# A two-layer graph kernel: another chain ahead of the first products, first units in another order, masks handed over tile by tile

## Chip, cores and metric

One core of one Trainium2 chip runs the whole kernel. The metric is the device time of one launch in microseconds (us): 1239.66 is the median of three runs of the kernel before (1238.9 to 1239.78).

## What is computed

`x` is 8192 x 128 in float32, `adj` 8192 x 8192 in int32 (0 or 1 here, about 8 ones in a row). Both layers normalise `x`, cut it at zero, mix rows by `adj` and add the result to `x`.

```python
h = jnp.maximum(_layernorm(x, axis=-1), 0.0)
x = x + _L0_gnn_ref(h, adj, L0_gnn_a)
h = jnp.maximum(_layernorm(x, axis=-1), 0.0)
x = x + _L1_gnn_ref(h, adj, L1_gnn_w1, L1_gnn_w2, L1_gnn_w3, L1_gnn_bias)
# first layer
h1 = h @ a[:d]
h2 = h @ a[d:]
e = jax.nn.leaky_relu(h1 + h2.T, negative_slope=0.01)
attention = jax.nn.softmax(jnp.where(adj > 0, e, NEG_BIG), axis=1)
return attention @ h
# second layer: o1 for adj == 1, o2 for adj == 2, o3 for adj == 3
return o1 + o2 + o3 + bias
```

## The kernel before

**The first layer in factors.** exp(leaky_relu(h1 + h2)) is written as a number of the source row times the larger of two other numbers, one of the target row and one of the source row. So a mask tile, 128 sources by 1024 targets, is one Vector instruction: `rise` (the row of the targets, spread over the partitions) against a scalar of the source (`ranks`), the larger of the two, times the byte of `adj`. Its result is a float32 whose two halves are read as two fp16 numbers, a high and a low part. TensorE multiplies these with the fp16 values of the 128 sources (`ef`, again a high part, the "head", and a low part, the "tail"): high x head, high x tail and low x head, three matmuls of 129 columns for each 128 targets.

**Units.** The targets are cut into 8 blocks of 1024 (`i`), the sources into 64 tiles. A unit is two source tiles against one block; 32 units make a block, 256 the layer. `UNITS` is their order, `n` counts them. Unit n has 2 mask instructions and 48 matmuls. The order of each engine is written out by hand in four parallel programs; semaphores tie them.

- GpSimd (POOL, `load`) fetches unit n of `adj` from HBM and narrows it to a byte on the way. It has 36 places (`KEPT`) and keeps at most 12 loads in flight (`FLIGHT`): load n is issued when load n-12 has landed.
- SyncE (SP) writes each unit that the second layer needs again to a scratch in HBM. Ahead of unit 0 it waits for the scores in row form (`rowed`) and writes them to HBM too.
- VectorE (DVE, `masks(n)`) writes the two tiles of unit n into one of `MASKS` = 3 buffers. It waits for the load and, from n = 3, for `masks_used`, which TensorE raises once after the whole of unit n-3.
- TensorE (PE, `weigh(n)`) waits for both tiles of unit n (`masks_ready`), then runs its 48 matmuls.
- Between them stand other pieces of Vector work. `value_tails(q)` makes the tails of part q of the values (parts of 2, 2, 4, 8, 8 ... tiles) from what ScalarE has weighted. `weights_back` stands after unit 1, the copy of the scores as a row after unit 2, `least_score` after unit 3. `finish(i-1)`, 21 small instructions, closes block i-1, after the fifth unit of block 1 and after the third unit of each later block.
- In blocks 1 to 7 TensorE also does part of the second layer with bytes still at hand (`add_near`, "direct" units).

**The prologue.** Vector takes mean and variance of 9 pieces of `x`; ScalarE subtracts and cuts (`eased`). The two scores of 16 chunks of four tiles come by two ways: Vector's `dot` for the six chunks in `BY_DVE`, TensorE's transpose, ScalarE's copy (`transfer`, three chunks late) and TensorE's product for the ten others, which Vector then reads (`take`). Then one chain of short steps: `hc` (scores times 1/std), the largest per partition (`most`), a transpose on TensorE, the largest of that row (`rowmax`), a product with a row of ones on TensorE to spread it (`spread`), a copy (`top0`), two differences (`off`, `srise`), three exponentials on ScalarE, a split into two fp16 (`lifted`, `head`, `pair`), a transpose of the first block's numbers on TensorE (`risen`), ScalarE's copy of it to SBUF (`rise_out`), the first mask in two halves. `busy(k)` are filler matmuls between these steps.

**The end.** The second layer runs over `LOADS` in two halves s = 1 and s = 0. Vector's `check_again` looks at each re-read block for values other than 0 and 1. At the close of each half, eight chunks pass one by one through TensorE (product, `moved`), Vector (scale, `go`), TensorE (transpose `flip`, which waits for `go`), Vector (add, `summed`) and ScalarE's output DMA (`stored`). In half 1 Vector has 14 checks ahead of its first chunk. The ScalarE program of the block ends with a wait until all output has landed; then come the barrier of the five engines, a read of the flag `bad` by each, and a branch over the general path.

The weights for the mean of all rows (`backs`) go with four tiny matmuls per unit, from unit 1 on.

## Time and profile before

| what | us |
|---|---|
| median of three runs | 1239.66 |
| the profiled execution, its own time | 1238.48 |
| its span, first to last instruction | 1236.9 |
| TensorE busy | 1205.5 |
| TensorE idle (span less busy) | 31.4 |
| VectorE busy | 909.2 |
| ScalarE busy | 166.1 |

The profile's page gives for each engine the busy time, the load of every fortieth of the span, the chain of waits that ended last, and groups of equal instructions. The trace behind it can be asked for a stretch: what ran, how long, and what ended the idle time before it.

### The profile page before, as it was taken

What the parts mean: (1) busy time and instruction counts of PE and PEld (TensorE: products, weight loads), DVE (VectorE), ACT (ScalarE), POOL (GpSimd) and SP (SyncE); (2) the same over time, 40 slices, a digit from 0 to 9 for tenths busy, and PEclk for the clock granted to TensorE, in tenths of its full rate; (3) what the DMA queues carried; (4) which work ended last, traced back from release to release, by engine and by line L of the source; (5) the groups of instructions that cost most, each with busy time, mean ns of one, the idle gap of its engine ahead of it and who ended that gap; (6) DMA issues with size and microseconds to landing.
All of it is one profiled execution on the core that took longest, in us unless ns stands there. A gap on an engine that the chain in (4) does not pass through costs nothing.

```text
span 1236.9 us, 33861 instructions
## 1 busy us (share of the span) xinstructions
PE 1205.5 (97%) x14866; PEld 957.2 (77%) x14866; DVE 909.2 (74%) x1281; ACT 166.1 (13%) x562; POOL 145.0 (12%) x271
## 2 busy tenths in 40 slices
PE   6899999999999999999999999999999999999997
PEld 5799999989989988888888888888788545444443
DVE  9899998897897888778877777778676563563332
ACT  7490030020021002002100110001100100000000
POOL 3211111111111111111111111100000000000000
PEclk9999999999999999999999999999999999999999
DMA  9999999999999999999999999831100664954402
GB/s 190 117 179 166 177 174 174 177 184 175 166 185 154 150 156 155 149 137 158 143 134 126 151 128 106 75 43 36 37 36 2 233 244 132 376 190 146 177 18 70
DMA packets 105864, 177.07 MB, mean 143 GB/s; under 512 B 8608, under 2 KB 41568, under 8 KB 105712
## 3 DMA queue, kind: packets, MB, share of 16 engines
q0 software_dynamic: 38944, 75.06, 56.2%
q1 hardware_dynamic: 39520, 79.74, 18.9%
q10 hardware_dynamic: 27248, 20.06, 5.4%
q8 instruction: 119, 1.95, 0.6%
q14 instruction: 33, 0.27, 0.1%
HBM read 326.31 MB, written 49.84 MB: 304 GB/s over the span
## 4 chain that ended last, share of the span: by engine, by line
PE 77%; DVE 2%; issue 0%; ACT 0%; DVEq 0%
PE fp_bank L1519 19%; PE fp_bank L1491 15%; PE fp_bank L1460 14%; PE fp_bank L1464 14%; PE fp_bank L1462 14%; DVE fp_seen L1149 1%; PE fp_bank L1509 1%; PE fp_bank L1545 1%; PE fp_bank L1501 0%; DVE fp_both L1129 0%; DVE fp_ef L1424 0%; DVE fp_xin L1176 0%; ACT fp_values L947 0%; DVE fp_ef L1429 0%; DVEq L1148 0%
## 5 line engine op out<-in xcount | busy, mean ns | idle before, releaser
L1129 DVE SCALAR_TENSOR_TENSOR fp_both<-fp_rise,fp_pair,fp_a 128x1024 f32<-128x1024 f32 x511 | 629.7, 1282 | 159.1 <-issue 158.6
L1460 PE MATMUL fp_bank<-fp_ef,fp_both 128*128 128x129 f16 x4096 | 704.3, 220 | 8.5 <-DVE fp_both L1129 5.6
L1464 PE MATMUL fp_bank<-fp_ef,fp_both 128*128 128x129 f16 x4096 | 704.3, 220 | 0.0
L1462 PE MATMUL fp_bank<-fp_ef,fp_both 128*128 128x129 f16 x4096 | 704.3, 220 | 0.0
L1460 PEld LDWEIGHTS fp_bank<-fp_ef,fp_both 128*128 128x128 f16 x4096 | 400.8, 98 | 23.4 <-issue 9.9
L1462 PEld LDWEIGHTS fp_bank<-fp_ef,fp_both 128*128 128x128 f16 x4096 | 400.7, 98 | 13.2
L1464 PEld LDWEIGHTS fp_bank<-fp_ef,fp_both 128*128 128x128 f16 x4096 | 400.8, 98 | 0.0
L1066 POOL DMA_DIRECT2D fp_a<-in_adjG x256 | 135.4, 532 | 670.5 <-DMA fp_a<-in_adjG 329.6
L1491 PE MATMUL fp_bank<-fp_a,fp_values 128*128 128x512 fp8e4 x896 | 211.7, 379 | 0.0
L1519 PE MATMUL fp_bank<-fp_a,fp_values 128*128 128x512 fp8e4 x832 | 183.2, 379 | 0.0
L1519 PEld LDWEIGHTS fp_bank<-fp_a,fp_values 128*128 128x128 f16 x832 | 81.4, 98 | 94.3
L1491 PEld LDWEIGHTS fp_bank<-fp_a,fp_values 128*128 128x128 f16 x896 | 83.2, 98 | 79.3
L1149 DVE SCALAR_TENSOR_TENSOR fp_seen<-fp_a,fp_seen 128x1024 int32<-128x1024 int32 x52 | 63.7, 1224 | 49.2 <-DMA fp_a<-a_scratch 47.4
L1138 DVE SCALAR_TENSOR_TENSOR fp_seen<-fp_a,fp_seen 128x512 int32<-128x512 int32 x112 | 76.9, 686 | 0.0
L1519 PE MATMUL fp_bank<-fp_both,fp_values 128*128 128x512 fp8e4 x320 | 72.3, 379 | 0.0
L906 ACT ACTIVATE fp_part<-fp_bank,fp_bcol,fp_unscale 128x512 f32<-128x512 f32 x14 | 10.1, 774 | 381.7 <-PE fp_bank L1491 381.7
L1519 PEld LDWEIGHTS fp_bank<-fp_both,fp_values 128*128 128x128 f16 x320 | 31.3, 98 | 37.8
L1149 DVE SCALAR_TENSOR_TENSOR fp_seen<-fp_both,fp_seen 128x1024 int32<-128x1024 int32 x20 | 24.5, 1225 | 21.8 <-DMA fp_both<-a_scratch 21.0
L912 ACT ACTIVATE fp_tmp<-fp_xin 128x128 f32<-128x128 f32 x56 | 16.5, 296 | 123.1 <-DVE fp_xin L1176 123.1
L1424 DVE SCALAR_TENSOR_TENSOR fp_ef<-fp_bank,fp_unscale,fp_a 128x512 f32<-128x512 f32 x14 | 10.4, 750 | 30.7 <-PE fp_bank L1519 30.7
L1090 POOL DMA_DIRECT2D fp_ef<-x_scratch x2 | 3.4, 1704 | 239.0 <-DMA x_scratch<-fp_xin 165.0
L931 ACT ACTIVATE fp_tmp<-fp_xin,fp_shift,fp_rstd 128x128 f32<-128x128 f32 x64 | 25.5, 481 | 28.7 <-DVE fp_shift L1199 28.7
(125 smaller groups left out, 433.3 us busy)
## 6 DMA issues: line engine op xcount, KB each, us to landing
fp_a<-in_adjG POOLq DMA_DIRECT2D x256, 256.0 KB, 36.0
a_scratch<-fp_a SPq DMA_DIRECT2D x144, 256.0 KB, 25.8
fp_a<-a_scratch SPq DMA_DIRECT2D x52, 512.0 KB, 6.0
fp_both<-a_scratch SPq DMA_DIRECT2D x20, 512.0 KB, 6.6
fp_xin<-in_x ACTq DMA_DIRECT2D x8, 512.0 KB, 27.3
x_scratch<-fp_xin ACTq DMA_DIRECT2D x8, 512.0 KB, 26.6
fp_ef<-x_scratch POOLq DMA_DIRECT2D x2, 2048.0 KB, 18.9
out<-fp_ef ACTq DMA_DIRECT2D x16, 256.0 KB, 2.3
```

The lines of the kernel that those rows point to most:

```text
L912: nc.scalar.activation(tmp[:, t, :], xin[:, t, :], ACT.Copy, accum_out=total[:, t:t + 1]).then_inc(added, 1)
L931: nc.scalar.activation(tmp[:, t, :], xin[:, t, :], ACT.Relu, bias=shift[:, t:t + 1], scale=rstd[:, t:t + 1]).then_inc(normed, 1)
L1066: pool.dma_start(a8[:, n % KEPT, :].bitcast(U8), adjG[i * NG + p // 2, :, p % 2 * 2:p % 2 * 2 + 2, :].rearrange("p t w -> p (t w)")).then_ ...
L1129: nc.vector.scalar_tensor_tensor(out=both[:, n % MASKS, jj, :, :].rearrange("p w k -> p (w k)").bitcast(F32), in0=rise[:, i % 2, :], scala ...
L1138: nc.vector.scalar_tensor_tensor(out=seen[:, 0:UNIT // 4], in0=a8[:, n % KEPT, :].bitcast(I32), scalar=OTHER_BITS, in1=seen[:, 0:UNIT // 4 ...
L1149: nc.vector.scalar_tensor_tensor(out=seen[:, :], in0=again[f % SLOTS][:, i % H, :, :].rearrange("p j w -> p (j w)") .bitcast(I32), scalar= ...
L1460: nc.tensor.matmul(acc(i, t), hi, ef[:, j, 0, :], start=fresh, stop=False, skip_group_check=True)
L1462: nc.tensor.matmul(acc(i, t), hi, ef[:, j, 1, :], start=False, stop=False, skip_group_check=True)
L1464: last = nc.tensor.matmul(acc(i, t), lo, ef[:, j, 0, :], start=False, stop=False, skip_group_check=True)
L1491: last = nc.tensor.matmul(near(half), vw[:, j, k, :], a8[:, n % KEPT, at:at + 512], start=(first and jj == 0 and k == 0), stop=False, skip ...
L1509: last = nc.tensor.matmul(side(i, k)[:, q * P:(q + 1) * P], hT[:, k, q * P:(q + 1) * P], wt[:, :], start=True, stop=True)
L1519: last = nc.tensor.matmul(chunk(c), vw[:, g * GT + jj, k2, :], again[f % SLOTS][:, k, jj, half * 512:(half + 1) * 512], start=(fresh and j ...
```

## The change

It has five parts.

1. **Scores.** Vector's chunks become 3, 6, 9, 12, 14, 15; TensorE's last is now 13. `stats` and `dot` are reordered; the last `dot` comes after the `take`s of all but the last run. ScalarE's copies follow a table (`COPY_AFTER`) instead of "three chunks late", and ScalarE also writes the column of std.
2. **The chain.** The scores of the sources are kept negated (`nh2`). The least per partition is spread over 128 columns as it is transposed, so that one reduction gives every partition the same number (`bottom0`): `rowmax`, `spread` and the `top0` copy go. One difference (`away0`) and two exponentials take the place of two and three. The first tile's mask reads the transposed row in PSUM; ScalarE's copy to SBUF follows later, once the mask has read it. The fillers become 6, 4, 2.
3. **First units.** In units 0 to 2 TensorE runs high x head and low x head of a tile first and all its high x tail after; it waits for heads and tails apart. `value_tails` 0, 1, 2 stand between the two tiles of units 0, 1, 2. The row copy moves from unit 2 to unit 5, `weights_back` from unit 1 to unit 6, the small matmuls of the mean from units 1 to 31 to units 8 to 31. SP writes units 0 to 4 to scratch without waiting for the row. ScalarE asks for the next block's row after all values, not after part 3.
4. **Handover.** `masks_used` is raised after each source tile; Vector waits tile by tile, and TensorE starts on the first tile of a unit when that one is ready. It holds in all 256 units.
5. **The end.** The four checks of the last load of half 1 move in between its chunks (chunks 1, 3, 5, 7). The wait for the last output goes from the end of ScalarE's program to the very end of the kernel, behind barrier, flag and branch.

```diff
-BY_DVE = (3, 5, 7, 9, 12, 15)
+BY_DVE = (3, 6, 9, 12, 14, 15)
...
-PE_RUNS = [(0, 2), (4, 4), (6, 6), (8, 8), (10, 11), (13, 13), (14, 14)]
+PE_RUNS = [(0, 2), (4, 5), (7, 8), (10, 11), (13, 13)]
...
-COPY_LAG = 3
+COPY_AFTER = {1: 0, 2: 1, 3: 2, 6: 4, 7: 5, 9: 7, 10: 8, 12: 10, 13: 11, 15: 13}
...
-BUSY = (3, 1, 6, 2)
+BUSY = (6, 4, 2)
...
@@ SyncE
-                    if n == 0:
+                    if n == ROW_AT:
                         sp.wait_ge(rowed, 2)
                         sp.dma_start(rise_row, row[:, :]).then_inc(rowed_out, 16)
...
@@ ScalarE
-                nc.scalar.activation(src[:, :], off[:, :], ACT.Exp).then_inc(exped, 1)
-                nc.scalar.activation(grown[:, 1, :], off[:, :], ACT.Exp, scale=SLOPE - 1.0).then_inc(exped, 1)
-                act.wait_ge(bounded, 2)
-                nc.scalar.activation(grown[:, 0, :], srise[:, :], ACT.Exp, scale=1.0 - SLOPE).then_inc(exped, 1)
+                nc.scalar.activation(grown[:, :, :], away0[:, :, :], ACT.Exp, scale=1.0 - SLOPE).then_inc(exped, 1)
+                nc.scalar.activation(src[:, :], away0[:, 1, :], ACT.Exp, scale=-1.0).then_inc(exped, 1)
                 weigh_values(0)
                 for k in range(2):
                     act.wait_ge(risen, k + 1)
+                    act.wait_ge(masks_ready if k else half_ready, 1)
...
-                act.wait_ge(stored, 2 * NCK * 16)
...
@@ VectorE, masks(n)
-                    if n >= MASKS:
-                        dve.wait_ge(masks_used, n - MASKS + 1)
...
+                        if n >= MASKS:
+                            dve.wait_ge(masks_used, 2 * (n - MASKS) + jj + 1)
...
-                                    in0=rise[:, 0, at], scalar=ranks[:, 1, j:j + 1], in1=a8[:, 0, at].bitcast(U8),
+                                    in0=rise[:, 0, at] if jj else bank[:, 4 + k, :], scalar=ranks[:, 1, j:j + 1],
...
+                        if n < 3 and jj == 0:
+                            value_tails(n)
...
@@ VectorE, prologue
-                nc.vector.tensor_tensor(hc[:, :, :], raw[:, :, :], rstd0[:, :].unsqueeze(1).to_broadcast([P, 2, NT]),
-                                        ALU.mult).then_inc(ended0, 1)
+                nc.vector.scalar_tensor_tensor(out=nh2, in0=raw[:, 1, :], scalar=-1.0, in1=rstd0[:, :],
+                                               op0=ALU.mult, op1=ALU.mult).then_inc(ended0, 1)
...
-                nc.vector.reduce_max(rowmax[:, :], bank[0:1, 6, 0:P], AX).then_inc(ended0, 1)
-                dve.wait_ge(spread, 1)
-                nc.vector.tensor_copy(top0[:, :], bank[:, 7, 0:1]).then_inc(topped0, 1)
+                nc.vector.tensor_reduce(bottom0[:, :], bank[:, 6, 0:P], AX, ALU.min).then_inc(topped0, 1)
...
@@ VectorE, last chunks
                         if c:
+                            if s and c % 2:
+                                check_again(NG // 2 - 1, c // 2, c // 2 + 1)
...
@@ TensorE, weigh(n)
-                    if n:
-                        pe.wait_ge(masks_ready, 2 * (n + 1))
-                    else:
-                        pe.wait_ge(half_ready, 1)
...
+                        if n < 3:
+                            pe.wait_ge(headed, j + 1)
+                        if n:
+                            pe.wait_ge(masks_ready, 2 * n + jj + 1)
+                        pe.sem_inc(pe_step, 1)
...
+                        if n < 3:
+                            pe.wait_ge(tailed, n + 1)
+                            for t in range(TB):
+                                hi = both[:, n % MASKS, jj, t * P:(t + 1) * P, 1]
+                                last = nc.tensor.matmul(acc(i, t), hi, ef[:, j, 1, :], start=False, stop=False,
+                                                        skip_group_check=True)
+                        if jj == 0:
+                            last.then_inc(masks_used, 1)
...
@@ end of the kernel
+        nc.scalar.wait_ge(stored, 2 * len(CHUNKS) * 16)
```

Where instructions stand, as the built programs have them. First VectorE from the reciprocal of std to the split into fp16, before (`fp_raw<-fp_bank` are the `take`s; the 16 rows of the last `dot` stand just ahead):

```order
L1322 RECIPROCAL fp_rstd<-fp_std 128x64 [waits fp_rooted0]
L1323 COPY fp_values<-fp_std 128x64
L1262 COPY fp_raw<-fp_bank 128x2x12 [waits fp_scored]
L1333 TENSOR_TENSOR fp_hc<-fp_raw,fp_rstd 128x128 [waits fp_inverted0,fp_taken,fp_dotted]
L1336 TENSOR_REDUCE fp_most<-fp_hc 128x1 [waits fp_ended0]
L1338 TENSOR_REDUCE fp_rowmax<-fp_bank 1x1 [waits fp_crossed]
L1340 COPY fp_top<-fp_bank 128x1 [waits fp_spread]
L1342 TENSOR_SCALAR fp_off<-fp_hc,fp_top 128x64 [waits fp_topped0]
L1344 TENSOR_SCALAR fp_srise<-fp_hc,fp_top 128x64
L1347 SCALAR_TENSOR_TENSOR fp_srcs<-fp_src,fp_rstd 128x64 [waits fp_columned,fp_exped]
L1350 TENSOR_SCALAR fp_lifted<-fp_grown 128x128 [waits fp_exped]
```

and now (the `dot` of chunk 15 stands between the second and the third of these rows):

```order
L1313 RECIPROCAL fp_rstd<-fp_std 128x64 [waits fp_rooted0]
L1254 COPY fp_raw<-fp_bank 128x2x12 [waits fp_scored]
L1324 SCALAR_TENSOR_TENSOR fp_hc<-fp_raw,fp_rstd 128x64 [waits fp_inverted0,fp_taken,fp_dotted]
L1327 TENSOR_REDUCE fp_least<-fp_hc 128x1 [waits fp_ended0]
L1328 TENSOR_TENSOR fp_hc<-fp_raw,fp_rstd 128x64
L1330 TENSOR_REDUCE fp_ends<-fp_wt 128x1 [waits fp_w_in]
L1332 TENSOR_REDUCE fp_bottom<-fp_bank 128x1 [waits fp_crossed]
L1335 TENSOR_SCALAR fp_away<-fp_hc,fp_bottom 128x128 [waits fp_ended0,fp_topped0]
L1337 TENSOR_SCALAR fp_wneg<-fp_wt 128x128
L1339 TENSOR_SCALAR fp_lifted<-fp_grown 128x128 [waits fp_exped]
```

The wait for `spread` is gone, the wait for ScalarE (`exped`) stands once ahead of `lifted`, and `srcs` has moved behind the split. Second, VectorE in the first units, now (`fp_both` are masks, `fp_ef<-fp_values,fp_ef` tails of 2, 2, 4 and 8 tiles):

```order
L1123 SCALAR_TENSOR_TENSOR fp_both<-fp_bank,fp_pair,fp_a 128x512 [waits fp_paired,fp_adj_in0,fp_risen]
L1123 SCALAR_TENSOR_TENSOR fp_both<-fp_bank,fp_pair,fp_a 128x512 [waits fp_risen]
L1273 TENSOR_TENSOR fp_ef<-fp_values,fp_ef 128x2x129 [waits fp_weighted]
L1123 SCALAR_TENSOR_TENSOR fp_both<-fp_rise,fp_pair,fp_a 128x512 [waits fp_rise_out] x2
L1131 SCALAR_TENSOR_TENSOR fp_both<-fp_rise,fp_pair,fp_a 128x1024 [waits fp_adj_in1]
L1273 TENSOR_TENSOR fp_ef<-fp_values,fp_ef 128x2x129 [waits fp_weighted]
L1131 SCALAR_TENSOR_TENSOR fp_both<-fp_rise,fp_pair,fp_a 128x1024
L1131 SCALAR_TENSOR_TENSOR fp_both<-fp_rise,fp_pair,fp_a 128x1024 [waits fp_adj_in2]
L1273 TENSOR_TENSOR fp_ef<-fp_values,fp_ef 128x4x129 [waits fp_weighted]
L1131 SCALAR_TENSOR_TENSOR fp_both<-fp_rise,fp_pair,fp_a 128x1024
L1273 TENSOR_TENSOR fp_ef<-fp_values,fp_ef 128x8x129 [waits fp_weighted]
L1131 SCALAR_TENSOR_TENSOR fp_both<-fp_rise,fp_pair,fp_a 128x1024 [waits fp_adj_in3,fp_masks_used]
```

Before, the first mask waited for ScalarE's copy, and three instructions for the weights back stood behind the third of the tails. Third, VectorE at the close of half 1, now; before, the rows `fp_seen<-fp_both` stood as four together ahead of the first `fp_moved`:

```order
L1153 SCALAR_TENSOR_TENSOR fp_seen<-fp_a,fp_seen 128x1024 [waits fp_summed_up] x3
L1413 SCALAR_TENSOR_TENSOR fp_ef<-fp_bank,fp_unscale,fp_a 128x512 [waits fp_moved,fp_rows_in,fp_part_in]
L1413 SCALAR_TENSOR_TENSOR fp_ef<-fp_bank,fp_unscale,fp_a 128x512 [waits fp_moved]
L1153 SCALAR_TENSOR_TENSOR fp_seen<-fp_both,fp_seen 128x1024 [waits fp_summed_up,fp_a8_in3]
L1420 TENSOR_TENSOR fp_ef<-fp_bank,fp_ef 128x512 [waits fp_flipped]
L1413 SCALAR_TENSOR_TENSOR fp_ef<-fp_bank,fp_unscale,fp_a 128x512 [waits fp_moved]
```

So the chunk's own instruction (L1413) no longer stands behind them.

## Rows read from the trace of the kernel before

**Rows 1.** The page: head and first line of part 1.

```profile
span 1236.9 us, 33861 instructions
...
PE 1205.5 (97%) x14866; PEld 957.2 (77%) x14866; DVE 909.2 (74%) x1281; ACT 166.1 (13%) x562; POOL 145.0 (12%) x271
```

**Rows 2.** Stretches: us, busy time of each engine, clock, DMA share, GB/s.

```profile
44.00:75.00 31.00, 25.91 (x451) 24.94 (x450) 28.85 (x32) 22.48 (x75) 5.29 (x10) 1.00 1.06 155
75.00:150.00 75.00, 75.00 (x1380) 74.99 (x1378) 72.74 (x73) 15.07 (x52) 13.86 (x25) 1.00 1.06 170
150.00:400.00 250.00, 246.61 (x3885) 228.88 (x3882) 216.05 (x245) 37.94 (x141) 38.80 (x75) 1.00 1.06 174
400.00:965.00 565.00, 565.00 (x7750) 476.18 (x7748) 433.01 (x484) 54.41 (x195) 67.62 (x128) 1.00 0.78 106
1060.00:1200.00 140.00, 140.00 (x650) 63.52 (x649) 56.31 (x49) 0.00 (x0) 0.36 (x1) 1.00 0.49 177
```

**Rows 3.** Timeline, end of the prologue: start, length, engine, line, what [idle before].

```profile
36.35 0.56 DVE L1262 COPY fp_raw<-fp_bank 128x24 f32<-128x24 f32 x6 [0.94 <-PE fp_bank L1571]
...
38.06 0.17 DVE L1262 COPY fp_raw<-fp_bank 128x8 f32<-128x8 f32 x1 [1.15 <-PE fp_bank L1571]
...
38.40 0.29 DVE L1333 TENSOR_TENSOR fp_hc<-fp_raw,fp_rstd 128x128 f32<-128x128 f32 x1 [0.17 <-DVE fp_raw L1262]
...
39.57 0.28 DVE L1338 TENSOR_REDUCE fp_rowmax<-fp_bank 1x1 f32<-1x128 f32 x1 [0.63 <-PE fp_bank L1576]
...
40.72 0.25 DVE L1342 TENSOR_SCALAR fp_off<-fp_hc,fp_top 128x64 f32<-128x64 f32 x1
...
41.59 0.23 DVE L1350 TENSOR_SCALAR fp_lifted<-fp_grown 128x128 f32<-128x128 f32 x1
...
43.98 1.09 ACT L1017 ACTIVATE fp_rise<-fp_bank 128x512 f32<-128x512 f32 x2 [1.15 <-PE fp_bank L1586]
```

**Rows 4.** The same timeline, first mask and first product.

```profile
44.61 1.42 DVE L1124 SCALAR_TENSOR_TENSOR fp_both<-fp_rise,fp_pair,fp_a 128x512 f32<-128x512 f32 x2 [0.67 <-ACT fp_rise L1017]
44.95 0.41 ACT L953 ACTIVATE fp_ef<-fp_values,fp_srcs 128x129 f16<-128x129 f32 x1
45.25 0.40 ACT L955 ACTIVATE fp_values<-fp_values,fp_srcs 128x129 f32<-128x129 f32 x1
...
45.47 0.22 PE L1460 MATMUL fp_bank<-fp_ef,fp_both 128*128 128x129 f16 x1 [0.54 <-issue]
```

**Rows 5.** Vector's tails of eight tiles, units 2 and 6.

```profile
53.83 1.23 DVE L1281 TENSOR_TENSOR fp_ef<-fp_values,fp_ef 128x1032 f16<-128x1032 f32 x1
66.63 1.24 DVE L1281 TENSOR_TENSOR fp_ef<-fp_values,fp_ef 128x1032 f16<-128x1032 f32 x1 [1.44 <-ACT fp_values L955]
```

**Rows 6.** Around unit 99: masks of unit 98 with what follows, product of unit 99.

```profile
344.91 2.48 DVE L1129 SCALAR_TENSOR_TENSOR fp_both<-fp_rise,fp_pair,fp_a 128x1024 f32<-128x1024 f32 x2 [1.97 <-issue]
...
355.44 0.22 PE L1460 MATMUL fp_bank<-fp_ef,fp_both 128*128 128x129 f16 x1 [0.78 <-DVE fp_both L1129]
```

**Rows 7.** Loads of `adj` by line, of 21:45, of 0:300.2, of 297:300.4 us.

```profile
L1066 POOL DMA_DIRECT2D fp_a<-in_adjG x10: 528/528/533, 21.6 to 44.0; - x10
...
L1066 POOL DMA_DIRECT2D fp_a<-in_adjG x99: 528/528/638, 14.1 to 299.8; - x99
...
DMA to landing us min/median/max: 39.0/39.1/39.2
```

**Rows 8.** Timeline, close of half 1.

```profile
1015.13 5.00 DVE L1149 SCALAR_TENSOR_TENSOR fp_seen<-fp_both,fp_seen 128x1024 int32<-128x1024 int32 x4
...
1020.05 1.40 DVE L1424 SCALAR_TENSOR_TENSOR fp_ef<-fp_bank,fp_unscale,fp_a 128x512 f32<-128x512 f32 x2
...
1020.85 0.66 PE L1545 MATMUL fp_bank<-top_ident,fp_ef 128*128 128x128 f32 x4 [2.67 <-DVE fp_ef L1424]
```

**Rows 9.** The last output DMA, by line.

```profile
L1049 ACTq DMA_DIRECT2D out<-fp_ef x1: 378/378/378, 1229.7 to 1229.7; - x1
DMA to landing us min/median/max: 2.4/2.4/2.4
```

More of the change, by code:

```diff
@@ L32 @@
 DE = 136
+ROW_AT, BACK_AT, MEAN_AT = 5, 6, 8
 CH = 4
@@ L1145, in check_again @@
                     done = CHECKED_TO[f] - len(each)
-                    for at, i in enumerate(each):
+                    for at, i in list(enumerate(each))[first:last]:
                         if done + at:
@@ L1409, in _ @@
                     for f, (half, g, each) in enumerate(LOADS):
-                        if half == s and f > 3:
+                        if half == s and f > 3 and not (s == 1 and g == NG - 1):
                             check_again(f)
@@ L1575, in _ @@
                 pe.wait_ge(ended0, 2)
-                nc.tensor.transpose(bank[0:1, 6, 0:P], most[:, :], ident[:, :]).then_inc(crossed, 1)
+                nc.tensor.transpose(bank[:, 6, 0:P], least[:, 0:1].to_broadcast([P, P]), ident[:, :]).then_inc(crossed, 1)
                 busy(BUSY[1], 0)
-                pe.wait_ge(ended0, 3)
-                pe.wait_ge(wide_one, 1)
-                nc.tensor.matmul(bank[:, 7, 0:1], ones[:, :], rowmax[:, :], start=True, stop=True).then_inc(spread, 1)
-                busy(BUSY[2], 0)
                 pe.wait_ge(paired, 4)
```

149 lines of the change are left out of this document (70 added, 79 removed).

## Prediction

> **What bounds the kernel now.** I read the page first. TensorE is busy for 1205.5 of 1236.9 us and no other engine comes near [rows 1], so time can be won only where TensorE stands still, and there are 31.4 us of that. The sums by stretch say where [rows 2]: from 75 to 150, 400 to 965 and 1060 to 1200 us it has no idle time at all. From 44 to 75 us it lacks 5.1 us (31.00 less 25.91) and from 150 to 400 us 3.4 us (250.00 less 246.61). The rest lies ahead of the first product at 45.47 us [rows 4], in one stop of 2.67 us near 1020 us [rows 8], and at the very end: the last output DMA is issued at 1229.7 us [rows 9], and the span goes on for 7.2 us.
>
> The last thing to read is the stream of loads. From 44 to 400 us the DMA share is 1.06 [rows 2]: the queues are full. A unit cannot be masked before it has landed, however early the engines are.
>
> **1. The start of the product stream.** (a) Scores. Vector pauses 0.94 us ahead of the `take`s and 1.15 us ahead of the last one [rows 3], since TensorE's last chunk comes late. It still does six `dot`s, but the last now stands between the `take`s and fills these pauses: 2.1 us. Two of seven `take`s go, at 0.09 us each (0.56 us for six [rows 3]), and the copy of std goes to ScalarE: 0.3 more. So `nh2` starts at 36.0 us where `hc` started at 38.40 [rows 3], 2.4 us sooner. TensorE's last chunk is 13, not 14, so its product is done in time. (b) `rowmax`, `spread` and `top0` took from 39.57 to 40.72 us [rows 3]; one reduction of about 0.3 us replaces them: 0.8 us. (c) Differences and exponentials took from 40.72 to 41.59 us [rows 3]; one difference and one exponential, each of 128 numbers, take about 0.65: 0.2 us. (d) The first mask no longer waits for ScalarE's copy, 43.98 to 44.61 us [rows 3, 4]: 0.6 us. Reading PSUM costs it nothing by a near row: 1.40 us for two instructions of 512 numbers from PSUM, 1.42 from SBUF [rows 8, 4]. Sum 4.0 us: first product at 41.5 us. Lower bound 3.0: the six fillers ahead of the transpose may hold it up, or the `dot`s may wait for ScalarE. Upper bound 4.6.
>
> **2. The rest of the first block.** The work of TensorE is the same; only its stops count. With tails apart and tiles handed over singly, units 0 to 2 run with stops of 0.2 to 0.3 us. Then a new late one shows: ScalarE. It weights a tile in two steps of 0.30 us [rows 4] and starts on the third tile once the copy of the row is out, about 42.7 us. Fourteen tiles take 8.3 us, so the tails of part 3 cannot start before 51.0; 1.2 us for them [rows 5] and 1.4 for the mask put unit 3 at 53.6 us. In the trace Vector made the same tails at 53.83 us [rows 5], so 2.8 us are kept there, and more than 1 us comes on top because neither the row copy nor the weights back stand in that place now and unit 3 starts on one tile. `weights_back` and the tails at unit 6 then cost one stop of 1 us. The stop of 1.44 us for weighted values at 66.63 us [rows 5] goes, since ScalarE no longer waits for the row to reach HBM. In sum the stops of this stretch shrink little, from about 4.5 us (5.1 less what lies ahead of the first product [rows 2, 4]) to about 4.1. At the end of block 0 TensorE is ahead by 4.4 us (between 3.0 and 5.5).
>
> **3. Handover by tile.** The 3.4 us from 150 to 400 us [rows 2] are stops where `finish` holds Vector for 5 us and TensorE has used up its masks. Now Vector can refill half a buffer 1.3 us sooner (24 matmuls at 0.054 us, 75.00 over 1380 [rows 2]), and TensorE can start on a first tile 1.2 us, half of the 2.48 of two masks [rows 6], before the second is there. Together that is 2.5 us for each stop, and the `finish`es of three blocks share the 3.4 us, so I take all of it as gone: 7.8 us ahead. The added waits and increments I cost at nothing: from 75 to 150 us some 26 units end with one of each and TensorE shows no idle time [rows 2].
>
> **4. The loads take part of it back.** Load 98 is the ninety-ninth issued, at 299.8 us, and lands 39.05 us later [rows 7]: 338.9 us. Its first mask starts at 344.91 us [rows 6], so there are 6 us to spare, and the kernel is to run 7.8 us earlier. Behind masks 98 stands the `finish` of block 2, and only then mask 99. From the first mask 98 to the first product of unit 99 it is 10.53 us in the trace (344.91 to 355.44) [rows 6]; handed over by tile it is 1.20 less, 9.33. So unit 99 cannot start before 348.2 us, 7.2 us ahead of the 355.44 of before. That holds if the loads keep their times, and they should: their pace is the queues', whose bytes don't change. After unit 99 TensorE finds its masks ready again. So 7.2 us stay of steps 1 to 3, and this holds even if step 1 or 2 brings 0.6 us less. If loads came 1 us earlier, all 7.8 would stay.
>
> **5. Close of half 1.** Vector's four checks take 5.00 us from 1015.13, the chunk's own instruction comes at 1020.05, and TensorE waits 2.67 us for it [rows 8]. With the checks behind it the instruction starts at 1015.1, and TensorE needs it at 1018.2 (1020.85 less 2.67). Each check then adds 1.25 us to a round of 16 products at 0.215 us (140.00 us over 650 [rows 2]), in which Vector works 1.4 us. The load that waits for these checks goes out 2 us later; behind it lie several microseconds of products. 2.7 us, with 0 as lower bound.
>
> **6. The end.** The last output DMA is issued at 1229.7, takes 0.38 us and lands 2.4 us after its start [rows 9]; until then, 1232.1, ScalarE holds back the barrier. Now it reaches the barrier at 1230.1 us. The 4.8 us from landing to span end (barrier, flag, branch) run unchanged, and the landing is hidden in them: 2.0 us. Bounds 0 and 2.3.
>
> **Sum.** 7.2 + 2.7 + 2.0 = 11.9 us. Against the profiled execution's own 1238.48 us that is 1226.6; it lies 1.2 us below the median, so the forecast for the median is 1239.66 less 11.9, or 1227.8 us.
>
> **Rivals.**
>
> *The loads are no bound* (12%). SP's first five stores go out 20 us earlier, when the queues carried loads alone, and ScalarE's transfers shift too; if loads come 1 us or more earlier, unit 99 is free: 7.8 + 2.7 + 2.0 = 12.5, 1227.2 us; with step 1 at its upper bound 1226.6. Against it: share 1.06, no room [rows 2].
>
> *The loads come later* (15%). The same stores compete with early loads. Up to 44.0 us a load goes out every 2.49 us (21.6 to 44.0, ten of them), later every 3.32 (299.8 less 44.0 over 77) [rows 7]; that prices a store at 0.8 us, five at 4. If load 98 comes up to 4 us later, 3.2 us stay instead of 7.2: 7.9 in all, 1231.8 us. Against it: the same bytes have passed long before unit 98, only in another order.
>
> *The end does not shrink* (9%). If the branch or the last wait itself ends the span no earlier, 9.9 us: 1229.8. For it: nothing in the rows shows what the final 4.8 us need.
>
> *Handing over costs TensorE time* (4%, the slower side). Place: the end of each first tile, in all 256 units, where an increment and a wait are added. Were each of the two a pause of one matmul's pitch, 0.054 us, they would cost 27.6 us, and 27.6 less 11.9 is 15.7 us slower: 1255.4. It decides from 46 ns each (11.9 us over 256). Against it: step 3's row with no idle time over 26 such boundaries.
>
> The Trainium skill, in "TensorE: Matmul & The Clock Gate" under "The cost: per-tile semaphore tail", says that increments on matmuls serialise at about 26 ns each and advises one on the last matmul only, which speaks against this change. By that estimate 256 more would take 6.7 us and leave 1234.5 us, a case that I give 5%. Its figures are for tiles that end together; here 24 matmuls lie between two increments, and the row from 75 to 150 us does not agree with it.
>
> **Chances.** Forecast 55%, and with the cases above 100%. The range from 1225.0 to 1233.0 us takes in the loads' two cases, the end that does not shrink, and step 5 at nothing (1230.5). It leaves out the cost of the handover. A change under 0.2%, 2.5 us, could hardly be told from none; so slower is the handover case, 4%, with same at 3% for a handover near 46 ns, and faster 93%.
>
> **What would show it.** First product near 41.5 us; units 0 to 2 without long stops; unit 3 near 53.6 us after a wait for weighted values. No stop of over 0.5 us at the close of block 0. Vector waiting for loads for the first time, between units 74 and 114, and a stop of under 1 us ahead of unit 99 at 348 us. No stop for `go` at the close of half 1. Some 5 us between the issue of the last output DMA and span end. If the first matmul of a second tile follows with a pitch over 0.06 us, or if TensorE stops between 400 and 965 us, I am wrong on the handover; if load 98 lands elsewhere than at 339 us, on the loads.

## The result and the profile after

| | before | changed |
|---|---|---|
| median, us | 1239.74 (5 runs, 1238.9 to 1241.81) | 1233.49 (5 runs, 1231.2 to 1235.43) |
| profiled execution, own time | 1238.48 | 1231.20 |
| its span | 1236.9 | 1226.4 |
| own time less span | 1.6 | 4.8 |

The ratio is 0.9947, with a 95% interval from 0.9931 to 0.9962: 6.2 us faster, where 11.9 were forecast, and 0.5 us above the top of the range. Two things stand out already. In the profiled executions the span fell by 10.5 us and the time by only 7.3. And the profiled execution was the fastest of the five.

The head and first lines of the page of the changed kernel answer to [rows 1]; below them stands its chain that ended last, which had no DMA in it before:

```profile
span 1226.4 us, 34627 instructions
...
PE 1204.1 (98%) x14864; PEld 956.2 (78%) x14864; DVE 918.1 (75%) x1277; ACT 166.4 (14%) x562; POOL 146.3 (12%) x270
...
q8 instruction: 121, 1.98, 0.6%
...
PE 71%; DMA 27%; DVE 1%; issue 0%; SPq 0%; POOL 0%; POOLq 0%; DVEq 0%
DMA fp_a<-in_adjG 23%; PE fp_bank L1518 20%; PE fp_bank L1490 14%; PE fp_bank L1450 12%; PE fp_bank L1453 12%; PE fp_bank L1455 12%; DMA a_scratch<-fp_a 3%; PE fp_bank L1508 1%; DMA fp_values<-in_x 1%; PE fp_bank L1544 1%; PE fp_bank L1500 0%; SPq L853 0%; DVE fp_both L1131 0%; DVE fp_xin L1175 0%; DVE fp_xin L1180 0%
```

The same stretches as in [rows 2], 5 us earlier (columns as there):

```profile
40.00:70.00 30.00, 26.14 (x439) 24.69 (x438) 28.22 (x31) 29.81 (x100) 5.76 (x11) 1.00 1.07 132
70.00:145.00 75.00, 75.00 (x1396) 74.99 (x1394) 74.21 (x80) 8.11 (x28) 14.95 (x24) 1.00 1.06 175
145.00:395.00 250.00, 247.26 (x3887) 229.27 (x3885) 217.86 (x241) 37.93 (x141) 39.67 (x75) 1.00 1.06 171
395.00:960.00 565.00, 565.00 (x7753) 476.02 (x7752) 440.51 (x483) 55.12 (x196) 68.20 (x129) 1.00 0.78 107
```

From 145 to 395 us TensorE still lacks 2.7 us (250.00 less 247.26) where 3.4 were to go; from 70 to 145 and from 395 to 960 us it has no idle time, and behind that it waits once more, for 0.4 us, near the end. The timeline at the places of the forecast's steps (start, length, engine, line, what, [idle before]), to be read against [rows 3, 4, 5, 6]:

```profile
35.73 0.23 DVE L1324 SCALAR_TENSOR_TENSOR fp_hc<-fp_raw,fp_rstd 128x64 f32<-128x64 f32 x1 [0.18 <-DVE fp_raw L1254]
...
37.77 0.23 DVE L1339 TENSOR_SCALAR fp_lifted<-fp_grown 128x128 f32<-128x128 f32 x1 [0.24 <-ACT fp_grown L1012]
...
39.48 1.41 DVE L1123 SCALAR_TENSOR_TENSOR fp_both<-fp_bank,fp_pair,fp_a 128x512 f32<-128x512 f32 x2 [0.30 <-PE fp_bank L1581]
...
40.29 0.23 PE L1450 MATMUL fp_bank<-fp_ef,fp_both 128*128 128x129 f16 x1
...
49.99 1.24 DVE L1273 TENSOR_TENSOR fp_ef<-fp_values,fp_ef 128x1032 f16<-128x1032 f32 x1 [1.71 <-ACT fp_values L958]
...
340.37 2.48 DVE L1131 SCALAR_TENSOR_TENSOR fp_both<-fp_rise,fp_pair,fp_a 128x1024 f32<-128x1024 f32 x2 [0.46 <-DMA fp_a<-in_adjG]
...
349.70 0.22 PE L1450 MATMUL fp_bank<-fp_ef,fp_both 128*128 128x129 f16 x1 [1.18 <-DVE fp_both L1131]
```

`nh2` starts at 35.73 us (forecast 36.0), the first mask reads PSUM at the same 0.7 us for 512 numbers, and the first product starts at 40.29. The last two rows are the first mask of unit 98, for which VectorE stood ready and waited for the load, and the first product of unit 99, 9.33 us later. That wait is new, and it is not one unit's. Vector's waits from 150 to 400 us (what was waited for: us in total, times, longest):

```profile
DVE fp_both L1131 <- DMA fp_a<-in_adjG: 26.7, 40, 1.5
DVE fp_both L1131 <- PE fp_bank L1455: 4.2, 7, 0.8
```

Before, no mask waited for a load there: each started at least 4.2 us behind its landing. The loads of `adj` of the first 305.3 us, and load 98 alone with its landing, answer to [rows 7]:

```profile
L1066 POOL DMA_DIRECT2D fp_a<-in_adjG x99: 528/528/636, 14.1 to 305.1; - x99
...
L1066 POOL DMA_DIRECT2D fp_a<-in_adjG x1: 528/528/528, 305.1 to 305.1; - x1
...
DMA to landing us min/median/max: 35.1/35.1/35.1
```

Load 98 lands at 340.2 us, 1.3 later than forecast. Close of half 1, against [rows 8], VectorE and then TensorE:

```profile
1009.20 0.75 DVE L1413 SCALAR_TENSOR_TENSOR fp_ef<-fp_bank,fp_unscale,fp_a 128x512 f32<-128x512 f32 x1
1012.48 0.75 DVE L1413 SCALAR_TENSOR_TENSOR fp_ef<-fp_bank,fp_unscale,fp_a 128x512 f32<-128x512 f32 x1 [2.53 <-PE fp_bank L1518]
1013.14 1.22 DVE L1153 SCALAR_TENSOR_TENSOR fp_seen<-fp_both,fp_seen 128x1024 int32<-128x1024 int32 x1
...
1012.27 0.60 PE L1544 MATMUL fp_bank<-top_ident,fp_ef 128*128 128x128 f32 x4
```

The stop for `go` is gone. In the lines below, "lead" is how much earlier than in the kernel before the first product of a unit starts: 5.2 us at unit 0, 5.4 at unit 34, 7.5 at unit 38 (behind the old stop at 154 us), 6.5 at unit 70, 6.1 at unit 86, 5.7 from unit 99 to the end of the first layer, and 8.6 for the last matmul of the kernel. So the start and the handover brought 7.5 us, the loads took 1.7 back between units 66 and 99, the close brought 2.9. From the start of the last matmul to the execution's own end it took 9.8 us before and now takes 11.1. The length of a stop of TensorE is given, from here on, from the start of one matmul to the start of the next.

### The profile page after: what moved, and what is told of

Same layout as the page of the kernel before. It is cut to its first block, busy times and chain, and to the rows that moved or that the text cites. A ratio compares the mean times of both kernels' runs of the same rounds, so it can differ in the third digit from the quotient of the medians.

```text
span 1226.4 us, 34627 instructions
## 1 busy us (share of the span) xinstructions
PE 1204.1 (98%) x14864; PEld 956.2 (78%) x14864; DVE 918.1 (75%) x1277; ACT 166.4 (14%) x562; POOL 146.3 (12%) x270
## 3 DMA queue, kind: packets, MB, share of 16 engines
q8 instruction: 121, 1.98, 0.6%
## 4 chain that ended last, share of the span: by engine, by line
PE 71%; DMA 27%; DVE 1%; issue 0%; SPq 0%; POOL 0%; POOLq 0%; DVEq 0%
DMA fp_a<-in_adjG 23%; PE fp_bank L1518 20%; PE fp_bank L1490 14%; PE fp_bank L1450 12%; PE fp_bank L1453 12%; PE fp_bank L1455 12%; DMA a_scratch<-fp_a 3%; PE fp_bank L1508 1%; DMA fp_values<-in_x 1%; PE fp_bank L1544 1%; PE fp_bank L1500 0%; SPq L853 0%; DVE fp_both L1131 0%; DVE fp_xin L1175 0%; DVE fp_xin L1180 0%
## 5 line engine op out<-in xcount | busy, mean ns | idle before, releaser
L1131 DVE SCALAR_TENSOR_TENSOR fp_both<-fp_rise,fp_pair,fp_a 128x1024 f32<-128x1024 f32 x510 | 637.8, 1281 | 145.6 <-issue 74.0
L1453 PEld LDWEIGHTS fp_bank<-fp_ef,fp_both 128*128 128x128 f16 x4048 | 395.4, 98 | 13.2
L1413 DVE SCALAR_TENSOR_TENSOR fp_ef<-fp_bank,fp_unscale,fp_a 128x512 f32<-128x512 f32 x14 | 10.5, 750 | 29.6 <-PE fp_bank L1518 29.6
```

The source lines that it names most:

```text
L1131: nc.vector.scalar_tensor_tensor(out=both[:, n % MASKS, jj, :, :].rearrange("p w k -> p (w k)").bitcast(F32), in0=rise[:, i % 2, :], scala ...
L1453: nc.tensor.matmul(acc(i, t), hi, ef[:, j, 1, :], start=False, stop=False, skip_group_check=True)
```

## Experiments

"Own time less span", below also "the gap", is the time between the last instruction of the profile and the execution's own end, given as the range over all runs of a kernel. Times are medians, places and leads come from the one profiled execution of each kernel; "before" in the first four runs was 1239.40 us, in the next four 1239.33, then 1239.95 and 1239.24.

### The end, first round

Against the changed kernel, e1 has both of these lines; e2 has the added one and keeps the other:

```diff
@@ ScalarE, end of its program in the block
+                act.wait_ge(stored, 2 * NCK * 16)
@@ end of the kernel
-        nc.scalar.wait_ge(stored, 2 * len(CHUNKS) * 16)
```

and e3 moves the last line:

```diff
+        nc.scalar.wait_ge(stored, 2 * len(CHUNKS) * 16)
         refused = nc.values_load(bad[0:1, 0:1], min_val=0, max_val=1)
...
-        nc.scalar.wait_ge(stored, 2 * len(CHUNKS) * 16)
```

> The changed kernel with one thing undone: ScalarE's wait for the last output stands again at the end of its own program, ahead of the barrier, and none stands behind the branch. In the profile of the changed kernel the barrier comes 10.5 us earlier than before (1221.84 against 1232.36), but the execution only 7.3 us earlier (1231.20 against 1238.48). Theory A, that a wait of its own behind the branch costs more than the landing that it hides: from the start of the last matmul to the end of the execution it took 10.0 us in the kernel before (1238.48 less 1228.5) and 11.3 in the changed one; with the old end it is 10.0 again, so the time falls by 1.3 us, to 1232.2 for the median, and the execution's own time is about 1.6 us more than its span. Theory B, that this gap came with something else of the change: median 1233.5 or more (the landing stands in front of the barrier again: 1235.5), with own time less span still near 4.7.

Measured: 1235.14 us, ratio 0.9964 (0.9950 to 0.9977); own time less span 4.3 to 5.0. Theory A fell. With the old end the kernel is slower, and from the last matmul to the end it takes 13.4 us in place of 11.1: the new end does bring 2.2 us, as step 6 said. But 13.4 us with the same end as before, where that took 9.8, means that something else of the change costs here: 2.9 us behind the last instruction that the profile shows (the gap is 4.5 in the profiled execution, 1.6 before), and 0.7 ahead of it (the last output lands 3.0 us after its issue, 2.4 before).

> The changed kernel with the wait for the last output in both places: ahead of the barrier and again behind the branch, where it is met at once. Theory A1, that it is the instruction behind the branch that costs, whatever it waits for: the landing is paid ahead of the barrier and the 3.3 us behind the branch as well, so 2.0 more than the changed kernel: 1235.5. Theory A2, that it costs only because it is still waiting or is met late: as with the old end alone, 1232.2. Either way own time less span tells: 4.6 or 1.6 us.

Measured: 1234.98 us, 0.9966 (0.9954 to 0.9978), 4.4 to 5.0. The number is A1's, but e1, with no wait behind the branch at all, gives the same: a wait that is met at once costs nothing there.

> The changed kernel with the wait for the last output on ScalarE between the barrier and the read of the flag, ahead of the branch. Theory A: nothing stands behind the branch, so own time less span is 1.6 us again; the landing (3.1 us after the issue of the last output) holds only ScalarE, whose flag and branch come 2.2 us after the barrier, while TensorE's long branch (3.4 to 3.7 us) runs from the barrier on. 0.3 to 2.0 us less than the old end, so 1230.2 to 1231.9. Theory B: as the changed kernel, 1233.5.

Measured: 1232.15 us, 0.9947 (0.9933 to 0.9960), 4.4 to 5.2. The gap is B's. From the last matmul to the end 11.2 us: as good as the changed kernel's end, so what counts is that the landing is no longer ahead of the barrier.

### The loads

SyncE of the changed kernel, e4:

```diff
-                    if n == ROW_AT:
+                    if n == 0:
                         sp.wait_ge(rowed, 2)
```

and e8, without the edit of e4:

```diff
                         sp.wait_ge(adj_in[n % FLIGHT], in_by(n))
+                        sp.wait_ge(masks_ready, 2 * min(n + 10, NU))
```

> The changed kernel with SP's wait for the row ahead of the first store again, as before the change, so that no store runs beside the first loads. In the changed kernel load 12 lands at 56.0 us where it landed at 51.5 before, load 36 at 133.0 against 128.7, load 66 at 234.3 against 229.6; and from unit 48 to 114 each mask starts 0.2 us after its load. Theory C, that the early stores took the slack and hold back the masks: loads land 4 us earlier up to unit 70, the stops at 242 and 251 us shrink from 1.85 to about 0.9 us, and about 1.0 to 1.5 us are won at the end of the first layer: median 1232.0 to 1232.5. Theory D, that the queues' bytes alone set the time of load 98 (340.2 us now, 338.8 before), whatever the order: load 98 stays within 1 us of 340, the end of the layer within 0.4 us, median 1233.5. The spread of single runs, 4.2 us in the changed kernel, should shrink under C, since fewer units wait for their load.

Measured: 1230.80 us, 0.9930 (0.9916 to 0.9943). Load 12 lands at 52.1 us, 36 at 128.5, 66 at 230.2, 98 at 339.3; the lead at unit 255 is 6.6 us. The median fell by more than theory C asked for, and the spread is 1.6 us. Load 98 stayed within 1 us of 340, as D had it, and unit 99 still follows it (9.5 us behind its landing, as in the changed kernel).

> The changed kernel with every store to scratch held back until the masks ten units later are written, so that the loads have the queues to themselves for longer. With the row wait ahead of the first store alone, the first layer ended 0.9 us earlier in the profile and the median was 1230.8 instead of 1233.5; a stop of 2.0 us was left at 346.8 us, ahead of unit 99, whose load landed at 343.6. Theory C, that loads held masks back: the stores of units 0 to 9 move behind about ten more loads, load 98 lands some 5 us earlier than 340, the stop ahead of unit 99 falls to 1.0 us or less, the gain at unit 255 is 7.5 us or more, and the median 1229.9 or less, with single runs within 2 us. Theory D, that the stop stands for other reasons (the finish of block 2 alone): the stop stays at 1.4 to 2.0 and the median at 1230.8.

Measured: 1229.84 us, 0.9921 (0.9907 to 0.9934), spread 1.1 us, lead at unit 255 7.8 us. Load 98 lands at 335.7 us. The stretch from 150 to 400 us and Vector's waits in it, for this kernel (columns as above):

```profile
150.00:400.00 250.00, 250.00 (x3936) 232.84 (x3934) 221.57 (x235) 39.32 (x143) 39.10 (x74) 1.00 1.06 174
```

```profile
DVE fp_both L1132 <- PE fp_bank L1456: 24.1, 16, 1.8
...
DVE fp_both L1132 <- DMA fp_a<-in_adjG: 0.4, 1, 0.4
```

The 26.7 us in which masks waited for loads have become waits for TensorE, and TensorE has no idle time left in 250 us, though the DMA share (1.06) is the same and not a byte less is moved in all. The order of the bytes was what held the masks back. The loads are not far off even so: in e12, which has the same order, this stretch still has

```profile
DVE fp_both L1132 <- DMA fp_a<-in_adjG: 4.8, 9, 0.9
```

and TensorE is busy throughout there too.

### Where the code lies

```diff
         with nc.If(refused > 0):
+            for _ in range(128):
+                nc.tensor.wait_ge(stored, 1)
             clear_semaphores(nc, stored)
```

Two such waits become one instruction, and none is ever executed. This is e6; e5 has 64 on `nc.scalar`, e10 has 8, and e9 has 484 on the old kernel, with the new end.

> The changed kernel with 32 more ScalarE instructions in the general path, which is never run; nothing else moves, and no instruction more is executed. The first four runs showed that the execution's own time exceeds its span by 4.3 to 4.9 us in every variant of the changed kernel, whatever end it has, against 1.5 to 1.8 in the kernel before. Theory F: the code at the very end of a program has to be fetched after the branch over the general path, and whether one block of fetched code holds it or two depends on how long the engine's program is; in the changed kernel one engine's end lies across two. ScalarE's program grew by 13 instructions. If the engine is ScalarE, own time less span falls from 4.7 to 1.6 us here; if it is TensorE, whose program grew by 503, it stays at 4.7. Theory G: the gap has nothing to do with where code lies (it comes from the semaphores, whose numbers moved, or from the store queue): 4.7 in both padded kernels.

Measured: 1232.22 us (2 runs), own time less span 4.9 and 5.1. Not ScalarE.

> The changed kernel with 64 more TensorE instructions in the general path, which is never run. Theory F with TensorE: own time less span falls to 1.6 us. Theory F with ScalarE or another engine: 4.7. Theory G: 4.7.

Measured: 1229.27 us (2 runs), 0.9916 (0.9898 to 0.9935), own time less span 1.7 and 1.8. Unused code took 3 us off the gap, and the median is 3.0 us under e5's and 4.2 under the changed kernel's; G fell.

> The changed kernel with 4 more TensorE instructions in the general path. The handover alone on the old kernel has a TensorE program three instructions longer than the changed kernel and no gap (1.65 us of own time over span); the changed kernel has it (4.7), and 64 instructions more remove it (1.7). If the boundary of a block lies within these three instructions, four more remove it as well: 1.7 us and a median near 1229.5. If it was another difference of the handover kernel, 4.7 and 1232.5 or more.

Measured: 1230.13 us (2 runs), own time less span 1.6 and 1.7. Four instructions are enough.

> The kernel before with the new end alone (the wait for the last output behind the branch), and 242 more TensorE instructions in the general path, which is never run: TensorE's program, counted in instructions with a matmul as two, then ends at the same place within a block of 256 as that of the changed kernel, less four. Theory F with TensorE: own time less span rises from 1.6 to 4.7 us although nothing more is executed. Step 6 apart from that: from the start of the last matmul (1228.70 before) to the own time it took 9.8 us before; the new end takes 2.2 off, as between the changed kernel with its two ends (13.4 and 11.1), and the code costs 3.0: 10.6. Median 1239.4 less 2.2 plus 3.0: 1240.2. If the place of the code is not what counts, the gap stays at 1.6 and the median is 1237.2.

Measured: 1240.51 us (10 runs), 1.0008 (0.9999 to 1.0017), own time less span 4.1 to 4.6. So the kernel before gets some 2.7 us of gap as well, by code that never runs. Counted by the built programs (a matmul as two), TensorE's program modulo 256 stands at 203 and 207 in the kernels that have the gap (this one, the changed one) and at 210, 211, 217 and 15 in those that don't (handover alone, four more, before, 64 more). The page's instruction queue q8 fits: 1.98 MB in 121 packets are 16 KB each, and 121 against 119 before for a program 502 instructions longer.

That the end of TensorE's program lies across two fetched blocks is thus inferred from where the gap comes and goes. The DMA records show fetches, but not what waits for them: in all 16 profiles one packet of 16 KB starts in q8 1.0 us after TensorE's branch, and one more 4.2 to 4.8 us after it, when the branch is over, with the gap and without. So the kernels with the gap fetch no block more; what fits is that they have to wait for the second one, and that is not shown. The Trainium skill, in "Runtime: NRT & Kernel Launch" under "Instruction fetch mechanics", has code fetched in blocks of 256 instructions, and a branch whose target is not at hand wait for its block. The trace agrees as far as it goes: TensorE's branch over the general path takes 3.4 to 3.8 us in every kernel here. What the rule leaves open is the other 3.0 us, if it is the next block, just behind the target, that costs them.

### Handover and close by themselves

e7 is part 4 of the change on the old kernel, e14 the new place of the four checks on the old kernel (both as in the diff of the change), e12 the edits of e8 and e6 together. e11 is this on the changed kernel, e13 the same on e12:

```diff
-                            dve.wait_ge(masks_used, 2 * (n - MASKS) + jj + 1)
+                            dve.wait_ge(masks_used, 2 * (n - MASKS) + 2)
...
-                            pe.wait_ge(masks_ready, 2 * n + jj + 1)
+                            pe.wait_ge(masks_ready, 2 * n + (jj + 1 if n < 3 else 2))
```

> The kernel before with the handover by tile alone (part 4 of the change), all else as before. The prediction's step 3: the stops at 154.8, 249.7 and 354.4 us (2.17, 0.92 and 1.00 over a pitch) shrink by up to 2.5 us each, so the first layer ends 3 to 4 us earlier; no load is late, since load 98 lands 6 us ahead of its mask in the kernel before. Each first-tile boundary keeps a pitch of 0.06 us. In the last execution's span 3.5 us less: 1233.4. Rival, that increments and waits cost TensorE 26 ns each (the Trainium skill, TensorE: Matmul & The Clock Gate, The cost: per-tile semaphore tail): 6.7 us more, 1242.6. Theory F with TensorE (its program is as long as in the changed kernel, within three instructions): own time exceeds the span by 4.7 us, so the median falls only to 1239.4 less 3.5 plus 3.1: 1239.0. Theory F with ScalarE, or G with the semaphores' numbers: 1.6 us, median 1235.9.

Measured: 1235.07 us, 0.9961 (0.9947 to 0.9974), own time less span 1.6 to 1.7. The stops at 155, 250 and 354 us are gone, and the lead at unit 255 is 4.1 us. The added increments cost nothing. F with TensorE had asked for a gap of 4.7, since this program is only three instructions longer; the 1.6 alone would have fitted F with ScalarE or G, which e5 and e6 exclude. Run e10 then made it fit F with TensorE: the gap goes with four instructions more, so the boundary can lie within those three. Here too loads set the end of the layer: VectorE's masks wait 18.6 us for them (27 times) from 150 to 400 us, and load 98, in an execution whose loads began 2.1 us late, lands at 341.8. So 4.1 us is not all that the handover can bring.

> The changed kernel with its increments by tile, but with the waits of the old handover from unit 3 on (Vector waits for the whole of unit n-3, TensorE for both tiles). Theory C, loads cap what is gained: the handover is worth 4.1 us on the kernel before (stops at 154, 250 and 354 us), but in the changed kernel most of that is time in which it waits for loads anyway. The stop near 150 us returns with 2.2 us, and the later stops shrink in return, since the loads then have more lead: unit 255 starts 4 us ahead of before, not 5 to 5.7, the median is within 1.5 us of the changed kernel's, 1233.5 to 1235.0. Rival, the parts add up: the whole 4.1 us are lost, 1237.6.

Measured: 1235.11 us (11 runs), 0.9966 (0.9957 to 0.9975): 4.8 us under its own before, where the changed kernel was 6.2 under its. The stop of 2.2 us at 151 us is back, those at 246 and 351 are 0.55 and 1.0; the lead at unit 255 is 3.7, against 3.6 to 5.7 (mean 4.9) in the seven profiles with the handover and early stores. So the handover, worth 4.1 us alone, is worth 1.2 to 1.4 here, and the rival's 1237.6 is excluded.

> The changed kernel with stores ten units later and 64 more TensorE instructions in the path that is never run: the two costs that the runs found, taken away together. They lie in different places, so they add: 1229.8 less 3.0, a median of 1226.8, own time less span 1.7 us.

Measured: 1226.43 us (4 runs, 1225.72 to 1226.61), 0.9893 (0.9878 to 0.9908); own time less span 1.6 to 1.8. The two costs add, and this version beats both kernels: 13.5 us under the one before. Its lead at unit 255 is 7.9 us, e8's 7.8: what steps 1 to 3 of the forecast came to without the loads.

> The kernel with late stores and the 64 unused TensorE instructions (median 1226.4), with the waits of the old handover from unit 3 on. On the old kernel the handover brought 4.1 us in the first layer, in the changed kernel with its early stores only 1.6 to 2.0. Theory C, that late loads took the rest: with the stores out of the way the handover is worth its full 4 us: 1230.4, and the stops at 150, 246 and 350 us return with 2.2, 0.9 and 1.0 us. Rival, that an earlier start overlaps with what the handover wins, loads or not: only 2 us, 1228.4.

Measured: 1233.83 us, 0.9962 (0.9948 to 0.9976). The profiled execution, 1230.49, is 4.2 us above that of e12 (1226.30), and the lead at unit 255 is 3.6 us for 7.9: theory C holds there. By the medians it is 7.4 us, which neither theory foresaw. The other four took 1233.8 to 1234.7, with a mean granted clock of 0.994 where the profiled one had 0.997; 0.3% of the time is 3.7 us. So a lower clock (last section) can account for the rest; where it fell in those four, no profile shows.

> The kernel before with the checks of the last load of half 1 between its chunks, nothing else (step 5 alone). The forecast was 2.7 us; in the traces of the two kernels TensorE passes this place 2.9 us faster than before. But in two profiles of kernels that keep the stop (the handover alone; the new end with padding) the granted clock was 0.94 in the 30 us around it, and TensorE came out another 1.7 us later. Theory K, that the stop can bring a lower clock behind it and its removal saves that too: median 3 to 4.6 us lower than before, and a narrower spread of the single runs. Rival, the stop alone: 2.7 to 2.9 us lower.

Measured: 1235.67 us (11 runs), 0.9972 (0.9963 to 0.9981): 3.6 us lower, but the interval, 2.4 to 4.6 us, holds both K and its rival. TensorE passes the place 2.9 us faster. The spread did not shrink, against K: 3.4 us for 11 runs. What the lower clock costs on average at this place is open.

## Why the prediction was wrong, by its steps

**Step 1, start: right, a little small.** Forecast 4.0 us (3.0 to 4.6); twelve profiles of kernels with the new chain give 4.0 to 5.2, mean 4.6, against the one profile of before (45.47 us; the three experiments with the old chain start at 44.95 to 46.64). The profile of the changed kernel is the earliest of the twelve. The transposes and the pass to the first mask were cheaper than taken: `lifted` to first mask 1.7 us (39.48 less 37.77), where 3.0 before less the 0.6 of step 1 (d) made 2.4.

**Step 2, rest of block 0: right.** Unit 3 starts at 52.6 to 53.7 us in the ten of these with the handover, at 54.0 in the two without (forecast 53.6), behind a stop of 2.9 us for tails that wait for ScalarE. The lead at unit 34 is 3.1 to 5.4, mean 4.1, with 4.4 forecast.

**Step 3, handover: right in its mechanism and alone worth a little more** (4.1 us, not 3.4); the cost of increments was rightly put at nothing: no idle time from 395 to 960 us, in e7 either.

**Step 4, loads: the first step that failed.** "That holds if the loads keep their times, and they should" named the condition, and it did not hold. The DMA queues of the changed kernel from 18 to 58 us (packets, MB, share of 16 engines):

```profile
q0 software_dynamic: 2036, 3.72, 91.9%
q1 hardware_dynamic: 732, 1.32, 9.8%
```

and of the one before from 18 to 55 us, up to the same stage:

```profile
q0 software_dynamic: 2110, 3.85, 103.4%
...
q1 hardware_dynamic: 11, 0.01, 0.1%
```

SP's five early stores run in q1, the loads in q0: what the stores took, the loads lost. Load 12 lands at 56.0 us for 51.5, load 36 at 133.0 for 128.7, load 66 at 234.3 for 229.6, load 98 at 340.2 for 338.8. From unit 48 to 114, 60 of the 67 units start their first mask 0.2 us behind their load (five of the other seven stand next behind a `finish`), and TensorE loses its lead at units 66 to 70, 82 and 99.

The limit that the step set at unit 99 was the right one, and exact in form: from the first mask 98 to the first product of unit 99 it is 9.33 us, as forecast, and that product starts 9.5 us behind the landing of load 98 in all nine profiles with the handover whose stores are not held back. What failed is the landing itself, taken at 338.9 us: in the seven profiles with the handover and the early stores it is 340.2 to 342.4, mean 341.1, and the lead at the end of the layer is 5.7 us in the changed kernel's profile, 4.9 on average, for 7.2. The rival "the loads come later" had the cause and the early stores, with 3.2 us left; it was given 15%, and the argument against it, that the same bytes had passed long before unit 98, is what the runs refute. Counted from the landing of load 0, load 98 lands after 317.8 us before, after 317.3 in e4, after 319.1 to 320.2 in the seven, and after 314.6 and 313.8 in e8 and e12. So e4 shows that the five early stores are the cause, and e8 that holding all stores back lifts the limit.

**Step 5, close: right**, 2.9 us for 2.7.

**Step 6, end: near, and the term beside it is the second step that failed.** The new end brings 2.2 us (2.0 forecast) where code placement costs its 3 us, and 1.4 where it does not; this is the time from the last matmul to the own end in the profiles:

| | without the gap | with the gap |
|---|---|---|
| old end | 9.7 to 9.8 (before, e7, e14) | 13.2, 13.4 (e2, e1) |
| new end | 8.3 to 8.5 (e6, e10, e12, e13) | 11.1 to 11.6 (changed, e4, e5, e8, e9, e11) |

But "the 4.8 us from landing to span end run unchanged" looked at the span, and the sum had no term for what lies between span and own time. That gap grew from 1.6 to 4.6 us. The sum took the gap for a constant. The change's 502 added TensorE instructions moved the end of its program to a bad place. No rival had it. "The end does not shrink" gave a time near it (1229.8) by another mechanism, which did not occur.

**The sum again,** with measured terms: 4.9 for the first layer, 2.9 for the close and 1.4 for the new end, less 2.9 for where the code lies, is 6.3 us, against 6.2 between the medians. In the profile itself it is 5.7 + 2.9 less the 1.3 by which the end grew (9.8 to 11.1), 7.3 us, against 7.3. Of the 5.6 us that the forecast was too high, 2.3 come from the landing of load 98 and 3.5 from the end; the close gave 0.2 back.

**Signs.** The forecast had named as its sign of being wrong on the loads that load 98 lands elsewhere than at 339 us; it landed at 340.2. VectorE's waits for loads began at unit 48, not 74, and the stop ahead of unit 99 was 1.4 us, where under 1 was expected. TensorE did not stop from 400 to 965 us, the sign against the handover.

**Rivals.** A cost of the handover on TensorE, whether 54 or 26 ns: excluded by e7, which is 4.3 us faster than before with 256 more increments. The estimate worked out from the Trainium skill ("TensorE: Matmul & The Clock Gate", "The cost: per-tile semaphore tail"), 6.7 us more, is not borne out where 24 matmuls lie between increments.

## What to carry over

When an engine that is late becomes earlier, look at the whole stream that feeds it, not at the one transfer with the least slack: a few transfers moved ahead of the stream delay everything behind them, and holding writes back by ten units was worth 3.2 us (e8 is 9.5 under its before, the changed kernel 6.2) without a byte less. A limit that is found rightly (unit 99 behind load 98) is worth no more than the time that goes into it. Compare the span and the execution's own time before costing an end: a program that only grows can move code behind its last branch, here for 3 us; a few unused instructions tell. And a single profile is one draw: lay the same step beside several before calling half a microsecond a finding.

## What was not expected of the hardware

**A stop of TensorE can bring its lower clock behind it.** Stretches of TensorE at work behind a stop, in the kernels e5 (behind the stop ahead of unit 3), e14 (behind that at 155 us) and e7 (close of half 1), one row each (columns as in [rows 2]):

```profile
54.00:57.00 3.00, 3.00 (x34) 3.00 (x33) 3.00 (x3) 3.00 (x12) 0.81 (x2) 0.58 1.08 124
```

```profile
158.00:161.00 3.00, 3.00 (x32) 3.00 (x30) 3.00 (x3) 2.98 (x16) 0.53 (x1) 0.52 1.07 176
```

```profile
1018.00:1020.00 2.00, 2.00 (x6) 0.66 (x5) 0.29 (x1) 0.00 (x0) 0.00 (x0) 0.50 0.37 105
```

The granted clock is 0.5 for 3.4 us each time, the lower level of 1.2 GHz; the changed kernel ran 57 matmuls from 54 to 57 us at 1.00 where e5 ran 34. Each such stretch costs 1.7 us, half its length. Ahead of them TensorE had stopped for 2.9, 2.2 and 3.1 us. It does not always happen: behind the stop at unit 3 (2.9 us, or 4.1 without the handover) in 8 of 12 profiles, behind the one at 155 us in 1 of 5, behind the one at the close in 2 of 3. The stop at unit 3 is the change's own: with the old chain the stops up to unit 6 are 0.9 to 1.6 us each, and in none of four profiles does the clock fall there. The profiled execution of the changed kernel had no such stretch, but that does not explain its being the fastest of five: another, with the same mean clock (0.998), took 1233.49 us. The landing of load 98, which differs by 2.2 us between seven profiles, is the likelier cause; not shown, since the other four have no profile. So a stop's price is its length and, in some executions, 1.7 us more, unless a later limit takes it up, as load 98 does here. What decides whether the clock falls is open.

**Early stores land sooner and still hurt.** A store to scratch lands in 9.2 us (median) in the changed kernel, 25.8 before, since fewer of them go out in a burst: where the first store waits for the row again (e4) it is 26.7 us, and where they are held back and spaced (e8) 11.0. What the early stores hurt are the loads beside them. The chain above also puts 3% on the stores themselves, e4's and e8's nothing; whether loads waited for places that a store still held, or only landed together with them, the rows do not tell apart.
